# One transformer block on one core: VectorE takes over the weight and bias remainders, the first modulation products grow to 128 columns, and the gated norm enters by transposes

**Profiler page.** How to read it: one execution, slowest core, us unless ns; L and a number is a source line. 1 busy time by engine, 2 the same in 40 slices (tenths; PEclk the granted TensorE clock), 3 DMA queues, 4 the chain that set the end, 5 groups by cost and what they waited for, 6 DMA issues and landing times.

```text
span 87.8 us, 1391 instructions
## 1 busy us (share of the span) xinstructions
PE 79.9 (91%) x455; PEld 69.2 (79%) x455; DVE 71.2 (81%) x180; ACT 51.5 (59%) x97; POOL 21.8 (25%) x37
## 2 busy tenths in 40 slices
PE   3999609999999999999999999999999999999950
PEld 2759308798888888897999999988788788999940
DVE  2056699944999999999989689977999999998570
ACT  2300645559999994999984350769977567500000
POOL 4003596440182634300013500576000000000000
PEclk9999995699999999999999999999999999999999
DMA  1699999999900000000000000000000000003341
GB/s 33 131 357 391 386 390 382 399 411 379 282 24 0 4 0 4 0 0 0 0 7 0 0 0 0 0 0 0 0 7 0 0 0 4 0 0 119 119 179 60
DMA packets 5307, 8.93 MB, mean 102 GB/s; under 512 B 819, under 2 KB 2739, under 8 KB 5301
## 3 DMA queue, kind: packets, MB, share of 16 engines
q1 hardware_dynamic: 4720, 8.78, 28.1%
q10 hardware_dynamic: 580, 0.07, 0.6%
HBM read 7.81 MB, written 1.05 MB: 101 GB/s over the span
## 4 chain that ended last, share of the span: by engine, by line
PE 81%; DMA 7%; DVE 6%; SPq 1%; POOL 1%; issue 0%
PE bank L923 23%; PE bank L753 14%; PE bank L888 8%; DMA x<-x_in 7%; PE bank L857 7%; PE bank L965 7%; PE bank L972 5%; PE bank L745 4%; PE bank L892 4%; PE bank L733 4%; DVE xn L421 3%; PE bank L771 2%; PE bank L808 1%; DVE stats L406 1%; POOL rstd L672 1%; PE bank L777 0%
## 5 line engine op out<-in xcount | busy, mean ns | idle before, releaser
L923 PE MATMUL bank<-hm_hi,w12q 128*128 128x512 f32 (+1 forms) x52 | 14.7, 365 | 0.0
L923 PE MATMUL bank<-hm_lo,w12q 128*128 128x512 f32 (+1 forms) x52 | 14.5, 360 | 0.0
L672 POOL TENSOR_TENSOR rstd<-var_eps,minus_half 128x2 f32<-128x2 f32 x8 | 6.2, 776 | 25.9 <-DVE neg_mean L413 25.9
L276 ACT ACTIVATE hm<-bank,mod,scale 128x256 f32<-128x256 f32 x16 | 8.1, 559 | 5.3 <-PE bank L745 3.5
L965 PE MATMUL bank<-w3q,hid_hi 128*128 128x256 f32 x48 | 10.7, 283 | 0.0
L923 PEld LDWEIGHTS bank<-hm_lo,w12q 128*128 128x128 f32 x52 | 9.2, 188 | 1.6
L385 ACT ACTIVATE sig<-bank 128x512 f32<-128x512 f32 (+1 forms) x12 | 7.1, 592 | 5.2 <-PE bank L923 5.1
L923 PEld LDWEIGHTS bank<-hm_hi,w12q 128*128 128x128 f32 x52 | 9.0, 189 | 1.4
L972 PE MATMUL bank<-w3q,hid_lo 128*128 128x256 f32 x40 | 9.9, 283 | 0.0
L406 DVE BATCH_NORM_STATS2 stats<-x 128x6 f32<-128x256 f32 x16 | 6.0, 416 | 4.0 <-DMA x<-x_in 3.9
L378 ACT ACTIVATE hid_hi<-hid 128x512 fp32r<-128x512 f32 (+1 forms) x12 | 7.6, 631 | 2.1 <-DVE hid L628 1.9
(11 more groups left out here) (101 smaller groups left out, 170.3 us busy)
## 6 DMA issues: line engine op xcount, KB each, us to landing
w<-w_t SPq DMA_DIRECT2D x2, 704.0 KB, 10.8
wm<-wmod SPq DMA_DIRECT2D x1, 768.0 KB, 12.5
out<-x SPq DMA_DIRECT2D x3, 256.0 KB, 2.1
w<-w_t SPq DMA_DIRECT2D x1, 640.0 KB, 12.2
x<-x_in SPq DMA_DIRECT2D x2, 256.0 KB, 5.4
wm<-wmod SPq DMA_DIRECT2D x1, 512.0 KB, 5.5
w_in<-w_in_t SPq DMA_DIRECT2D x1, 512.0 KB, 7.3
x<-x_in SPq DMA_DIRECT2D x1, 512.0 KB, 8.2
```

The lines of the kernel that those rows point to most:

```text
L276: nc.scalar.activation(hm[:, k, pair_cols(i)], turn_bank[layer][i][:, k * 2 * P:(k + 1) * 2 * P], ACT.Identity, bias=mod[:, shift_c, k:k + ...
L923: last = nc.tensor.matmul(up_bank[n % 3][m][:, cs], w12q[:, k, c0[m]:c0[m] + P], t[:, k, h * N + cs.start:h * N + cs.stop], start=(i == 0 ...
```

**Starting point.**

- time, median of 2: 90.61 us (90.41 to 90.81)
- the profiled execution: time, span: 89.76 us, 87.8 us
- mean granted TensorE clock: 0.981
- TensorE busy: 79.9 us (91% of the span)
- VectorE busy: 71.2 us (81%)
- ScalarE busy: 51.5 us (59%)
- GpSimd busy: 21.8 us (25%)
- chain of waits: share of TensorE: 81%
- chain of waits: DMA of x, VectorE, GpSimd: 7%, 6%, 1%

**Task.**

```python
mod = (_silu(L0_c) @ L0_wmod).reshape(1, 6, 1, -1)
sa, ca, ga, sb, cb, gb = (mod[:, 0], mod[:, 1], mod[:, 2], mod[:, 3], mod[:, 4], mod[:, 5])
ga = (2 * (ga >= 0) - 1) * jnp.maximum(jnp.abs(ga), 0.25)    # gb likewise
h = _layernorm(x) * (1 + ca) + sa
# attention of h
Q, K, V = split(einsum('bsd,ed->bse', h, W_in) + b_in)       # rope on half of Q's and K's features
A = jnp.sum(feature_map(K) * V, axis=-2)                     # feature_map: x / norm of x
Y = einsum('bsd,ed->bse', A[:, None, :] * Q, W_out) + b_out
x = x + ga * (Y + h)
h = _layernorm(x) * (1 + cb) + sb
# feed-forward of h; quantise: clip(round(w / mean|w|), -1, 1)
x = x + gb * ((sigmoid(h @ quantise(w1).T) * (h @ quantise(w2).T)) @ quantise(w3).T)
```

**Patch.** Weights and modulation columns lie in DRAM by partition, so that each load is one contiguous run per partition, and w_kv is loaded ahead of the second pair of x; the identity and three columns come in one load. The first four modulation columns are made as products with silu(c) spread over 128 columns. The remainders w_lo and of the bias move from GpSimd to VectorE, in halves by feature chunk k, and VectorE and ScalarE split the rounding of w_kv; ScalarE normalizes the second pair of x, VectorE the third and fourth. The key and value products of the first pair start after half of hm_hi, and the second turn moves in among them. In y, hm is gated and biased on ScalarE and added by transposes against the identity. The rotated keys are written over kv_in, and one product with the values replaces two. Quantization of w1 and w2 moves behind the queries.

```diff
-            sp.dma_start(wm[:, :, 0:GA * D], wmv[:, :, 0:GA * D]).then_inc(wm_a_loaded, 16)
+            for v in (CA, SA):
+                sp.dma_start(wm[:, v, :, :], wm_in[:, v, :, :]).then_inc(wm_a_loaded[v], 16)
+            sp.dma_start(w_kv[:, :, :], w_kv_in).then_inc(w_kv_loaded, 16)
             sp.dma_start(x[:, 2:4, :], xv[:, 2:4, :]).then_inc(x_loaded[1], 16)
-            sp.dma_start(w_in[:, :, 0:2 * D], wv[:, :, 0:2 * D]).then_inc(w_kv_loaded, 16)
...
 
-            act.dma_start(c[:, :], c_cols).then_inc(c_loaded, 16)
...
+            act.wait_ge(brow_loaded, 32)
+            nc.scalar.activation(brow_r[:, :], brow[:, :], ACT.Identity).then_inc(brow_hi_ready, 1)
...
             act.wait_ge(w_kv_loaded, 16)
-            nc.scalar.activation(w_hi[:, :, 0:2 * D], w_in[:, :, 0:2 * D], ACT.Identity).then_inc(w_hi_ready, 1)
+            nc.scalar.activation(w_hi[:, 0, 0:2 * D], w_kv[:, 0, :], ACT.Identity).then_inc(w_hi0_ready, 1)
 
             act.wait_ge(mod_a_ready, 2)
             modulate(0, 0)
-            act.wait_ge(brow_loaded, 32)
-            nc.scalar.activation(brow_r[:, :], brow[:, :], ACT.Identity).then_inc(brow_hi_ready, 1)
+            norm_apply(0, 1)
             modulate(0, 1)
...
-            abs_sums(0)
-            norm_apply(0, 2)
-            norm_apply(0, 3)
-            modulate(0, 2)
...
+            def gate_norm(k):
+                act.wait_ge(gate_ready, 1)
+                act.wait_ge(gated_bo_ready, 1)
+                nc.scalar.activation(hm[:, k, :], hm[:, k, :], ACT.Identity, bias=gated_bo[:, k:k + 1],
+                                     scale=rows_src[:, 0, k:k + 1]).then_inc(hg_ready, 1)
...
+            def high_hm(i, k):
+                cs = pair_cols(i)
+                dve.wait_ge(hm_ready, KC * i + k + 1)
+                nc.vector.tensor_copy(hm_hi[:, k, cs], hm[:, k, cs]).then_inc(hm_hi_ready, 1)
...
-            norm_stats(0, 0)
+            norm_sums(0, 0)
             dve.wait_ge(sig_c_ready, 1)
...
             norm_apply(0, 0)
+            dve.wait_ge(mod_summed, 2)
+            nc.vector.tensor_scalar(scale1[:, :], first_mods(CA), 1.0, None, ALU.add).then_inc(mod_a_ready, 1)
+            nc.vector.tensor_copy(mod[:, SA, :], first_mods(SA)).then_inc(mod_a_ready, 1)
+            dve.wait_ge(w_kv_loaded, 16)
+            w_hi_part(1, slice(0, 2 * D))
             dve.wait_ge(x_loaded[1], 16)
             norm_stats(0, 1)
-            dve.wait_ge(mod_summed, 1)
-            nc.vector.tensor_scalar(scale1[:, :], misc_cols(CA, GA), 1.0, None, ALU.add).then_inc(mod_a_ready, 1)
-            nc.vector.tensor_copy(mod[:, SA, :], misc_cols(SA, CA)).then_inc(mod_a_ready, 1)
-            norm_apply(0, 1)
-            split_hm(0, 0)
+            high_hm(0, 0)
+            high_hm(0, 1)
+            low_hm(0, 0)
+            dve.wait_ge(w_hi0_ready, 1)
+            w_lo_part(0, slice(0, 2 * D))
+            dve.wait_ge(w_hi_ready, 1)
+            w_lo_part(1, slice(0, 2 * D))
...
+            dve.wait_ge(brow_hi_ready, 1)
+            nc.vector.tensor_tensor(brow_r[32:33, :], brow[32:33, :], brow_r[32:33, :].bitcast(F32), ALU.subtract
+                                    ).then_inc(brow_lo_ready, 1)
             dve.wait_ge(x_loaded[2], 16)
             norm_stats(0, 2)
-            split_hm(0, 1)
+            high_hm(1, 0)
+            high_hm(1, 1)
+            low_hm(0, 1)
+            norm_apply(0, 2)
             norm_stats(0, 3)
...
+            high_hm(2, 0)
+            high_hm(2, 1)
+            low_hm(0, 2)
+            norm_apply(0, 3)
...
-                nc.vector.tensor_tensor(kr[:, s, :, :], kc[:, s, :, :], ks[:, s, :, :], ALU.add
+                dve.wait_ge(squares_done, 2 * i + 2)
+                nc.vector.tensor_tensor(kv_in[:, ts, 0:ROT], kc[:, s, :, :].rearrange("p t a d -> p t (a d)"),
+                                        ks[:, s, :, :].rearrange("p t a d -> p t (a d)"), ALU.add
                                         ).then_inc(rope_k_ready, 1)
                 dve.wait_ge(rope_k_ready, i + 1)
-                nc.vector.tensor_tensor(kv[:, 2 * i:2 * i + 2, 0:ROT],
-                                        kr[:, s, :, :].rearrange("p t a d -> p t (a d)"),
-                                        kv_in[:, 2 * i:2 * i + 2, D:D + ROT], ALU.mult).then_inc(kv_rot_ready, 1)
+                nc.vector.tensor_tensor(kv[:, ts, :], kv_in[:, ts, 0:D], kv_in[:, ts, D:], ALU.mult
+                                        ).then_inc(kv_ready, 1)
...
-            quantise(1, 0, 1)
+            quantise(0, 0, 1)
+            quantise(0, 1, 2)
...
-            def w_lo_part(n, cs):
-                pool.wait_ge(w_hi_ready, n)
-                nc.gpsimd.tensor_tensor(w_lo[:, :, cs], w_in[:, :, cs], w_hi[:, :, cs].bitcast(F32), ALU.subtract
-                                        ).then_inc(w_lo_ready, 1)
-
-            w_lo_part(1, slice(0, 2 * D))
...
+            def first_mod_columns(v):
+                for m in range(v * KC, (v + 1) * KC):
+                    for k in range(KC):
+                        last = nc.tensor.matmul(misc[:, m * P:(m + 1) * P], wm[:, m // KC, k, m % KC * P:(m % KC + 1) * P],
+                                                silu_c[:, k:k + 1].to_broadcast([P, P]), start=(k == 0),
+                                                stop=(k == KC - 1))
+                last.then_inc(mod_summed, 1)
...
+            def kv_first_pair():
+                pe.wait_ge(w_hi0_ready, 1)
+                for k in range(KC):
+                    pe.wait_ge(hm_hi_ready, k + 1)
+                    if k == 1:
+                        pe.wait_ge(w_hi_ready, 1)
+                    for t in (0, 1):
+                        kv_product(t, hm_hi, w_hi, k, first=(k == 0))
+                pe.wait_ge(hm_lo_ready, 1)
+                for t in (0, 1):
                     for k in range(KC):
-                        nc.tensor.matmul(kv_bank[t][:, :], x_part[:, k, t * P:(t + 1) * P], w_part[:, k, 0:2 * D],
-                                         start=(first and k == 0), stop=False)
-
-                for t in tiles:
-                    if t in (2, 3):
-                        pe.wait_ge(hm_ready, KC * (t - 1))
-                    if t >= 4:
-                        pe.wait_ge(kv_in_ready, t - 3)
-                    pe.wait_ge(hm_hi_ready, t // 2 + 1)
-                    pe.wait_ge(w_hi_ready, 1)
-                    term(t, hm_hi, w_hi, first=True)
-                for t in tiles:
-                    pe.wait_ge(hm_lo_ready, t // 2 + 1)
-                    term(t, hm_lo, w_hi)
-                for t in tiles:
-                    pe.wait_ge(w_lo_ready, 1)
-                    term(t, hm_hi, w_lo)
-                    pe.wait_ge(brow_lo_ready, 1)
-                    nc.tensor.matmul(kv_bank[t][:, :], ones_r[:, 0:P], brow_r[:, :], start=False, stop=True
-                                     ).then_inc(kv_done, 1)
+                        kv_product(t, hm_lo, w_hi, k)
+                pe.wait_ge(w_lo_ready, 1)
+                for t in (0, 1):
+                    kv_product(t, hm_hi, w_lo, 0)
+                turn(0, 1)
+                pe.wait_ge(w_lo_ready, 2)
+                for t in (0, 1):
+                    kv_product(t, hm_hi, w_lo, 1)
+                    kv_bias(t)
...
             keep_warm(bank[6], WARM_UP)
             pe.wait_ge(silu_ready, 1)
-            pe.wait_ge(wm_a_loaded, 16)
-            mod_columns(SA, GA)
+            for v in (CA, SA):
+                pe.wait_ge(wm_a_loaded[v], 16)
+                first_mod_columns(v)
             turn(0, 0, first=True)
             keep_warm(bank[6], KEEP_WARM)
-            turn(0, 1)
-            kv_tiles(0, 1)
+            kv_first_pair()
             pe.wait_ge(wm_ga_loaded, 16)
             pe.wait_ge(mod_a_ready, 2)
             mod_columns(GA, SB)
-            gamma(0)
+            kv_tile(2)
             turn(0, 2)
-            kv_tiles(2)
+            kv_tile(3)
+            kv_tile(4)
             turn(0, 3)
-            kv_tiles(3)
-            kv_tiles(4)
+            kv_tile(5)
...
                     for k in range(KC):
-                        nc.tensor.matmul(y_bank[i][:, e * D:(e + 1) * D], q[:, k, t * P:(t + 1) * P],
-                                         wa[:, k, :], start=(e == 0 and k == 0), stop=False)
+                        at = e * D + k * P
+                        nc.tensor.matmul(y_bank[i][:, at:at + P], hm[:, k, t * P:(t + 1) * P], ident[:, :],
+                                         is_transpose=True, start=(e == 0 and k == 0), stop=False)
                     for k in range(KC):
-                        at = e * D + k * P
-                        last = nc.tensor.matmul(y_bank[i][:, at:at + P], hm[:, k, t * P:(t + 1) * P],
-                                                gate_at[:, k, :], start=False, stop=(e == 1 and k == KC - 1))
+                        last = nc.tensor.matmul(y_bank[i][:, e * D:(e + 1) * D], q[:, k, t * P:(t + 1) * P],
```

(202 more changed lines are left out.)

94 lines of the change are left out of this document (33 added, 61 removed).

**After the run.** Run time went down by 3.6%.

| | before | after |
|---|---|---|
| median | 90.59 us (89.42 to 91.61, 10 runs) | 86.78 us (86.35 to 87.20, 11 runs) |
| the profiled execution: time, span | 89.76 us, 87.8 us | 87.32 us, 85.5 us |

The ratio is 0.9641, 95% interval 0.9596 to 0.9686: the kernel became 3.1 to 4.0% faster. Every ratio here leaves out the executions that took over 1.5% longer than the fastest of their kernel, five of the ten of before among them, so that it puts the lead at about 3.3 us and not at the 3.8 us between the medians. The two profiled executions lie only 2.4 us apart: the one of before is 0.8 us faster than its median, and the one of after, 0.5 us above its median, is slower than every timed run of its kernel. Sums from the two traces therefore come out low.

A forecast was written before the change was run, and what follows sets the result against it. TensorE was taken to bound the kernel from the first key and value product to the end; about 4 us from an earlier start plus 1.8 us less work, minus 2.4 us waiting, gave 3.4 us gained: 87.2 us, range 85.2 to 89.4.

The forecast's parts named there:

- The main cause: Ahead of the first key and value products: a 2.89 us normalization delays hm_hi, and it and GpSimd's 2.34 us w_lo slow each other.
- The size at the start: First key and value product near 11 us instead of 13.72; about 4 us gained when the first pair ends.
- The clock: In the first pair's stretch TensorE idles less, so its granted clock, 0.84 there, should stay higher; part of the 4 us.
- The work saved in y: Two transposes per tile replace two gate products in four instructions: 0.22 us saved for each of 8 tiles, 1.8 us in all.
- The loss to VectorE: TensorE gets ahead and waits for VectorE at wa, the second norm and the quantized weights: 2.4 us of 5.8 lost.
- The wait for quantized weights at up: TensorE waits for VectorE's quantization, now between the queries and up; part of the 2.4 us lost.
- the 3.4 us forecast: What was expected to arrive at up and at the end, of 5.8 us gained with 2.4 us lost.
- The way to end slower: Full VectorE carries the remainders, contention stays, up starts later, waits lower TensorE's clock: about 92 us; chance of slower 0.05.

**Why the prediction was right.**

The forecast was 87.2 us, in 85.2 to 89.4; measured were 86.78 us. It added up about 4 us from an earlier start of TensorE's key and value products and 1.8 us of TensorE work saved in y, and took off 2.4 us that TensorE would lose waiting for VectorE.

**The main cause: two moves at the start, the normalization off VectorE and w_lo off GpSimd.** The forecast said that the first key and value products waited for hm_hi (the rounded part of the normalized input), that hm_hi sat on VectorE behind a normalization of 2.89 us, and that this normalization and GpSimd's w_lo (the remainder of the weights) slowed each other. With the normalization put back the kernel took 1.36 us more, with w_lo and the bias remainder put back on GpSimd 1.36 us more, and with both 6.29 us more (93.07 us), beyond the 3.3 us by which the change is faster. The last number is not a share of the lead: with both put back the first pair of tiles is done 12.25 us behind the modulation, in the kernel before 9.16, after the change 6.10. The slowing is shown by the same instruction in two kernels: 0.74 us without w_lo on GpSimd, 2.76 us beside it. The Trainium skill, page "SBUF — State Buffer", section "SBUF: two separate sides", describes an exclusive lock on a port pair that VectorE and GpSimd share, under which the loser blocks for the whole instruction. The traces agree: with w_lo on GpSimd a VectorE instruction on two elements lasted 1.50 us instead of 0.17, and ended as w_lo did. By itself w_lo on GpSimd costs by coming late: TensorE waited 1.14 us for it.

**The size at the start.** Estimated were a first product near 11 us and a lead of about 4 us when the first pair ends; the traces have 11.13 us (13.72 before) and 3.28 us. This term was 0.7 us too large. Of the 3.28 us, 0.22 are there when the modulation is ready, 2.37 come between it and the first product, and 0.69 within the pair. hm_hi comes early as expected. One wait that the estimate did not have is that of a weight load for the normalized second pair, 0.49 us in the middle of the first pair. Ahead of it two small GpSimd instructions take 0.87 and 0.75 us beside VectorE's hm_lo and w_lo, 0.69 and 0.20 us at their shortest: the contention has become smaller, but it is not gone.

**The clock was a smaller part.** The forecast counted on a granted clock that stays up. It does (0.50 at 14 to 16 us before, the lower level of 1.2 GHz, and 1.00 after, 2.4 GHz). With 12 more filler products (their results are not used), and a clock of 1.00 from 13 us, the kernel before gained 0.7 us; its first pair became 1.4 us shorter from its first product on, but late fillers gave 0.8 us of that back. So the clock's part is put at 0.7 us by this run and at 1.4 us by an estimate from its trace. Together with the contention it weighs more: with both moves undone TensorE idled 3.80 us, and its clock was near 0.50 for 6 us behind that. The change itself also has one filler product more behind the first turn, 5 instead of 4; that was not tried alone.

**The work saved in y, 1.8 us, is lost, as expected.** A tile's gated norm takes 0.22 us instead of 0.44. But from the start of y to the first feed-forward product (up) it takes 12.08 us after and 11.92 before: TensorE waits 1.16 and 0.50 us for the second norm. On VectorE the first sum of y starts only behind two quantizations of weights, and the statistics of the second sum stand behind a third. The third and the fourth also stretch the GpSimd instruction on each chain, from 0.20 to 0.84 us and from 0.69 to 1.32 us. This is read from the trace; no run moved the quantizations. With the transposes replaced by products of twice the work the kernel took only 0.34 us more, which is within the scatter of the executions, and the two waits went to 0 and 0.21 us.

**The loss to VectorE.** Forecast were 2.4 us lost of 5.8. In the traces 3.28 + 1.76 = 5.04 us come in, and 2.31 us arrive at up: 2.7 us lost. Of these 0.8 are lost ahead of y (waits of 0.22 and 0.16 us at two weight loads and of 0.42 us for wa, the weights of y) and 1.9 in y (the two waits of 1.66 us together, and 0.14 us of products for a quantization threshold that now stand there). The wait for quantized weights at up, which the forecast named too, did not come. So the gain was put 0.7 us too high and the loss 0.3 us too low: of the 3.4 us forecast, 2.3 arrive in the traced pair. The ratio gives about 3.3 us (2.8 to 3.7), because the traced pair lies closer together than the kernels do. The mechanism holds, but that 87.2 and 86.78 us lie so close is in part luck.

**The way to end slower**, that VectorE takes the remainders while the contention stays, at about 92 us, did not come: GpSimd has no large subtraction left at the start. With the normalization and w_lo both put back, the contention gave 93.07 us.

What was not tried alone: the loads packed by partition, their order, and the halves of hm_hi. The first modulation is ready 0.22 us earlier in the traced pair; how much of that is theirs stays open.

**What to carry to other kernels.**

Look in the trace for a VectorE instruction that takes several times as long as its like, and for a GpSimd instruction that ends with it, or the other way round; the price is paid by whatever waits behind it, here TensorE. Two such moves can be worth more together than one by one, so undo them singly and together before judging either. Work taken off the busiest engine is only worth what the next engine can follow: here 1.8 us on TensorE were worth a few tenths at most, because VectorE and GpSimd set the next stage.

**What the runs showed of the hardware that was not expected.**

- The blocking hits tiny instructions fully: 1.50 us for one VectorE instruction on two elements per partition, 0.17 elsewhere. It does not hit all: the statistics beside the same w_lo kept their 0.74 and 0.30 us. It goes the other way too: while VectorE quantized for 0.95 us, GpSimd's product of two elements per partition took 0.84 us, 0.20 at its shortest. On the chain of the second norm that delay came ahead of the wait of 1.16 us on TensorE.
- Filler products did not hold the clock in one traced execution: in the kernel before with 16 fillers the granted clock was 0.67 in 8 to 10 us and 0.50 in 10 to 12 us, with TensorE busy throughout both, behind a stretch of one-column products; it was 0.95 in 12 to 13 us and 1.00 from there. What brought it down stays open: in the kernel before itself the same one-column products were followed by a clock of 1.00 in 8 to 10 us.
